# A graph-attention layer and a mixture of experts: the shared expert is computed inside the attention part

### What is the reference?

```python
# layer 0: graph attention over each tile of 128 tokens
h = layernorm(x) @ W
e = leaky_relu(h @ a[0] + (h @ a[1]).T, 0.2) + -1e9 * (1 - adj)
x = x + concat([softmax(e) @ h, h])
# layer 1: mixture of experts over all 8192 tokens
xf = layernorm(x)
shared_out = (silu(xf @ Wg.T) * (xf @ Wu.T)) @ Wd.T           # every token
affinity = sigmoid(xf @ gate_w.T)                             # 16 experts
_, sel = top_k(affinity + bias, 3)
gating = sel_aff / (sel_aff.sum(-1, keepdims=True) + 1e-09)
routed_out = sum(gating[k] * expert[sel[k]](xf))              # 3 of 16 experts
x = x + shared_out + routed_out
```

### What was edited?

The shared expert leaves the second part and becomes steps of the first part's loop, one group behind the routing. It works on the four tiles of a group at once and transposed: it takes the transposed rows that the router's logits use, splits them into high and low, and holds the weights stationary while 512 tokens move, so that the gated rows come out transposed and need no transposes for the down product. Its buffers lie over ring slots 2 and 3 and over the work buffers of the second part; the two PSUM banks that it needs come free by moving the logits and the ranks into other banks, with waits for these. Each group is stored as soon as its shared result is added. One more loop body behind the 16 (`late_groups`) does the shared expert of the last group, after the counts and before the table is read. The adjacency mask is now added by TensorE as a bfloat16 product into the scores; the one-hot and position steps are merged. The second part has only the 208 list tiles. The row indices of a tile are taken three tiles later, padding rows go to four separate sets of spare rows, one per transfer in flight, and only the first spare tile waits for the adds before it. The loads of ring slots 0 to 2 go before the first list tiles, those of 3 to 7 behind the first five.

```diff
-EARLY_STORES = TILES - 8 - 3
+EARLY_STORES = GROUPS - 4
+LATE = 1
 
 
...
     c[:, C_TILE:C_TILE + 2] = P * np.arange(2)[None, :] + p[:, None]
-    c[:, C_PAD + TAG] = TOKENS + p
+    c[:, C_PAD + TAG] = TOKENS + IN_FLIGHT * P
+    c[:, C_SPARE:C_SPARE + IN_FLIGHT] = TOKENS + P * np.arange(IN_FLIGHT)[None, :] + p[:, None]
     c[:, C_ONE:C_ONE + E] = 1.0
 
...
 
+        def over(name, at, shape, dt):
+            return nc.alloc_sbuf_tensor_at(name, shape, dt, offset=at)
+
+        group_floats = GS * P
+        slot_2 = ring_at + 4 * 2 * 2 * WX
+        sxh = over("sxh", slot_2, [P, KD, group_floats], F32R)
+        sxl = over("sxl", slot_2 + 4 * KD * group_floats, [P, KD, group_floats], F32R)
+        sgate = over("sgate", slot_2 + 8 * KD * group_floats, [P, KF, group_floats], F32)
+        shh = over("shh", work_at, [P, KF, group_floats], F32R)
+        shl = over("shl", work_at + 4 * KF * group_floats, [P, KF, group_floats], F32R)
+        shid = over("shid", work_at + 8 * KF * group_floats, [P, KF, group_floats], F32)
+        assert nc.sbuf_base >= work_at + 12 * KF * group_floats
+
+
         row_floats = ROW + -ROW % 8
         xl = [nc.alloc_sbuf_tensor_at(f"xl_{i}", [P, ROW], F32, offset=x1_at + 4 * row_floats * i) for i in range(BUFS)]
...
         p_n, p_pt, p_o = bank[4], bank[4], bank[6]
-        p_lg = bank[7][:, 0:GS * E]
-        p_rk = bank[5][:, 0:GS * E]
+        p_lg = bank[2][:, 512 - GS * E:512]
+        p_rk = bank[3][:, 512 - GS * E:512]
+        p_s = (bank[5], bank[7])
         p_xT, p_gu, p_hT, p_y = bank[0:2], bank[2:4], bank[4:6], bank[6:8]
...
+        def late_groups(eng, body):
+
+            for n in range(GROUPS, GROUPS + LATE):
+                body(n, n % 4, n // 4)
+
...
+            def store_group(g, p, r):
+
+                wait_alone(sp, s_fin[0], g + 1)
+                wait_alone(sp, s_fin[1], g + 1)
+                early = not isinstance(g, int) or g < EARLY_STORES
+                sp.dma_start(og[bass.ds(g + 0, 1)].squeeze(0), X1[:, bass.ds(4 * g, GS), :]).then_inc(
+                    s_store[0 if early else 1], 16)
+
+            stages(sp, (3, expert_weights), (-1, store_group))
 
 
...
+            for e in range(2):
+                wait(sp, s_w, 16 * e)
+                sp.dma_start(ring[:, e].bitcast(F32), split_w[e]).then_inc(s_w, 16)
+            stages(sp, (-1, store_group), groups=late_groups)
+            sp.wait_ge(s_w, 16 * 2)
+            sp.dma_start(ring[:, 2].bitcast(F32), split_w[2]).then_inc(s_w, 16)
             for i in range(X2_BUFS):
                 sp.wait_ge(s_scat[i], 16 * GROUP_SCATTERS * (GROUPS // X2_BUFS))
             sp.wait_ge(s_pad[0], 16 * (E // 2))
             sp.wait_ge(s_pad[1], 16 * (E // 2))
...
-            def store(t, u):
-
-                wait_alone(sp, s_fin, t + 1)
-                stored = s_store[1 if isinstance(t, int) and t >= EARLY_STORES else 0]
-                sp.dma_start(out[bass.ds(t + 0, 1)].squeeze(0), X1[:, bass.ds(t + 0, 1)].squeeze(1)).then_inc(stored, 16)
-
-            def step_b(j, u, r, in_b):
-                if kind(j, in_b, AHEAD) == "list":
+            for m in range(AHEAD):
+                load_tile(m, m)
+            for e in range(3, RING):
+                sp.wait_ge(s_w, 16 * e)
+                sp.dma_start(ring[:, e].bitcast(F32), split_w[e]).then_inc(s_w, 16)
...
             def copy_x2T(b, p, r):
                 act.wait_ge(s_t2, b + 1)
                 wait(act, s_lg, b)
+                wait(act, s_sxl, b)
                 nc.scalar.activation(x2T[:, 0], p_t[0][:], ACT.Copy)
                 nc.scalar.activation(x2T[:, 1], p_t[1][:], ACT.Copy).then_inc(s_x2T, 1)
+
+            def rows_high(s, p, r):
+
+                act.wait_ge(s_x2T, s + 1)
+                wait(act, s_su[1], s)
+                nc.scalar.activation(sxh[:], x2T, ACT.Copy).then_inc(s_sxh, 1)
+
+            def shared_silu(s, p, r):
+                for f in range(KF):
+                    act.wait_ge(s_sg[f], s + 1)
+                    wait(act, s_sm[f], s)
+                    nc.scalar.activation(sgate[:, f], p_s[f][:], ACT.Silu).then_inc(s_ssg[f], 1)
+
+            def gated_high(f):
+                def part(s, p, r):
+                    act.wait_ge(s_sm[f], s + 1)
+                    nc.scalar.activation(shh[:, f], shid[:, f], ACT.Copy).then_inc(s_shh[f], 1)
+                return part
 
             def split_next(e, p, r):
                 split_high(later(e, 1), p, r)
...
-            stages(act, (0, copy_x2T), (3, norm1), (0, exp_logits), (2, exp_scores), (3, copy_xnT), (1, guess2),
-                   (3, split_next), (2, copy_probT), (4, guess1), (3, copy_h), (1, norm2), (4, split_shared),
-                   (3, slope), by_four=(norm2,))
+            high0, high1 = gated_high(0), gated_high(1)
+            stages(act, (0, copy_x2T), (-1, shared_silu), (3, norm1), (0, exp_logits), (2, exp_scores), (3, copy_xnT),
+                   (1, guess2), (3, split_next), (-1, high0), (2, copy_probT), (-1, high1), (4, guess1), (3, copy_h),
+                   (1, norm2), (0, rows_high), (4, split_shared), (3, slope), by_four=(norm2,))
+            stages(act, (-1, shared_silu), (-1, high0), (-1, high1), groups=late_groups)
...
-            def norm_shared(t, u):
-
-                wait(act, s_tx, t - 3)
-                nc.scalar.activation(xs[u % 4][:], X1[:, bass.ds(t + 0, 1)].squeeze(1), ACT.Identity,
-                                     bias=ln2[:, bass.ds(t + 0, 1), 1], scale=ln2[:, bass.ds(t + 0, 1), 0]).then_inc(s_xsh, 1)
...
-            nc.vector.tensor_scalar(mask[:], mask[:], NEG, None, ALU.mult).then_inc(s_prep, 1)
+            nc.vector.tensor_scalar(mask[:], mask[:], NEG / SLOPE, None, ALU.mult).then_inc(s_prep, 1)
...
                 dve.wait_ge(s_att[0], b + 1)
-                nc.vector.tensor_tensor(att[:], att[:], mask[:].unsqueeze(1).to_broadcast([P, GS, P]),
-                                        ALU.add).then_inc(s_att[1], 1)
-
-            def attention2(b, p, r):
-
-                dve.wait_ge(s_att[1], b + 1)
-                nc.vector.tensor_reduce(nmax[:], att[:], AX_X, ALU.max, negate=True).then_inc(s_att[2], 1)
+                nc.vector.tensor_reduce(nmax[:], att[:], AX_X, ALU.max, negate=True).then_inc(s_att[1], 1)
...
                 dve.wait_ge(s_rt[5], a + 1)
-                iota = cs[:, C_IOTA:C_IOTA + E].unsqueeze(1).to_broadcast([P, TOP, E])
-                for j in range(GS):
-                    last = nc.vector.tensor_tensor(onehot[:, j], topf[:, j].unsqueeze(2).to_broadcast([P, TOP, E]),
-                                                   iota, ALU.is_equal)
-                last.then_inc(s_rt[6], 1)
+                iota = cs[:, C_IOTA:C_IOTA + E].unsqueeze(1).unsqueeze(1).to_broadcast([P, GS, TOP, E])
+                nc.vector.tensor_tensor(onehot[:], topf[:].unsqueeze(3).to_broadcast([P, GS, TOP, E]),
+                                        iota, ALU.is_equal).then_inc(s_rt[6], 1)
...
             def positions0(a, p, r):
 
                 dve.wait_ge(s_rk, a + 1)
-                nc.vector.tensor_tensor(rankb[:], p_rk.rearrange("p (j e) -> p j e", j=GS),
-                                        cs[:, C_BASE:C_BASE + E].unsqueeze(1).to_broadcast([P, GS, E]),
-                                        ALU.add).then_inc(s_pos[0], 1)
+                rank = p_rk.rearrange("p (j e) -> p j e", j=GS).unsqueeze(2).to_broadcast([P, GS, TOP, E])
+                nc.vector.tensor_tensor(selpos[:], onehot[:], rank, ALU.mult).then_inc(s_pos[0], 1)
 
             def positions1(a, p, r):
                 dve.wait_ge(s_pos[0], a + 1)
-                for j in range(GS):
-                    last = nc.vector.tensor_tensor(selpos[:, j], onehot[:, j],
-                                                   rankb[:, j].unsqueeze(1).to_broadcast([P, TOP, E]), ALU.mult)
-                last.then_inc(s_pos[1], 1)
+                nc.vector.tensor_reduce(posf[:], selpos[:], AX_X, ALU.add).then_inc(s_pos[1], 1)
 
             def positions2(a, p, r):
+
                 dve.wait_ge(s_pos[1], a + 1)
-                nc.vector.tensor_reduce(posf[:], selpos[:], AX_X, ALU.add).then_inc(s_pos[2], 1)
-
-            def positions3(a, p, r):
-
-                dve.wait_ge(s_pos[2], a + 1)
-                nc.vector.tensor_copy(pos[p][:], posf[:].rearrange("p j k -> p (j k)")).then_inc(s_pos[3], 1)
+                nc.vector.scalar_tensor_tensor(pos[p][:], topf[:].rearrange("p j k -> p (j k)"), float(REGION),
+                                               posf[:].rearrange("p j k -> p (j k)"), ALU.mult,
+                                               ALU.add).then_inc(s_pos[2], 1)
+
+            def rows_low(s, p, r):
+
+                dve.wait_ge(s_sxh, s + 1)
+                nc.vector.tensor_tensor(sxl[:], x2T, sxh[:].bitcast(F32), ALU.subtract).then_inc(s_sxl, 1)
+
+            def shared_gated(f):
+                def part(s, p, r):
+                    dve.wait_ge(s_su[f], s + 1)
```

(155 more changed lines are left out.)

176 lines of the change are left out of this document (71 added, 105 removed).

### What does the profiler show before the change?

One profiled execution on the slowest core, in us unless ns is written; L12 is line 12 of the kernel. 1 busy time (PEld: TensorE's weight loads), 2 busy tenths in 40 slices (PEclk: granted clock), 3 DMA queues, 4 the chain that ended last, 5 costly groups with the idle time before them and its releaser, 6 DMA issues.

```text
span 1098.1 us, 27155 instructions
## 1 busy us (share of the span) xinstructions
PE 910.9 (83%) x5663; PEld 799.3 (73%) x5664; DVE 629.5 (57%) x2274; ACT 559.5 (51%) x1571; POOL 561.1 (51%) x445
## 2 busy tenths in 40 slices
PE   2568777567543999999999999999999987989990
PEld 2457666556532888888888888888888876877880
DVE  3379877788843555655555555555555543535550
ACT  3467766567521555554555555555555543444550
POOL 2117888877777000000566666656656633727552
PEclk9886777778755999999999999999999999999996
DMA  7836757576537674112666666776666678756652
GB/s 258 285 140 234 264 204 246 184 265 227 202 108 179 231 252 145 48 52 89 116 109 105 105 107 109 162 160 109 109 104 105 107 194 236 113 130 105 101 76 25
DMA packets 91582, 167.37 MB, mean 152 GB/s; under 512 B 12688, under 2 KB 76944, under 8 KB 87440
## 3 DMA queue, kind: packets, MB, share of 16 engines
q0 software_dynamic: 41728, 62.65, 31.6%
q1 hardware_dynamic: 48656, 103.10, 28.0%
q10 hardware_dynamic: 1152, 1.12, 0.5%
HBM read 76.66 MB, written 90.16 MB: 152 GB/s over the span
## 4 chain that ended last, share of the span: by engine, by line
PE 58%; POOL 16%; DMA 12%; issue 8%; DVE 3%; POOLq 1%; ACTq 1%; ACT 1%; DVEq 0%
PE bank L1174 16%; PE bank L1176 16%; PE bank L1175 16%; POOL lists L495 14%; DMA out<-ysb,dest 8%; PE bank L1192 5%; PE bank L1156 5%; DMA X<-in_x 4%; POOL X L504 2%; ACTq L377 0%; DVE st L813 0%; POOLq L511 0%; PE bank L1128 0%; ACTq L378 0%; PE bank L1143 0%
## 5 line engine op out<-in xcount | busy, mean ns | idle before, releaser
L531 POOL DMA_INDIRECT out<-ysb,dest x208 | 323.5, 1555 | 408.1 <-DVE dest L997 297.6
L664 ACT ACTIVATE hTh<-bank 128x256 fp32r<-128x256 f32 x272 | 104.6, 385 | 293.7 <-PE bank L1192 293.7
L495 POOL DMA_INDIRECT lists<-ring,pos x192 | 202.0, 1052 | 74.1 <-issue 55.8
L1174 PE MATMUL bank<-ring,xTh 128*128 x416 | 183.1, 440 | 18.4 <-DVE xTl L1001 18.4
L1007 DVE TENSOR_TENSOR hTl<-bank,hTh 128x256 fp32r<-128x256 f32 x272 | 115.4, 424 | 93.5 <-ACT hTh L664 92.6
L1176 PE MATMUL bank<-ring,xTh 128*128 x416 | 165.8, 399 | 0.0
L1175 PE MATMUL bank<-ring,xTl 128*128 x416 | 165.0, 397 | 0.0
L997 DVE CAST dest<-xl 128x1 int32<-128x1 f32 x208 | 32.0, 154 | 214.3 <-issue 171.7
L1174 PE MATMUL bank<-ring,hTh 128*128 x416 | 135.1, 325 | 0.3 <-DVE hTl L1007 0.3
L659 ACT ACTIVATE xTh<-bank 128x256 fp32r<-128x256 f32 x272 | 104.8, 385 | 58.1 <-PE bank L1156 58.1
L1001 DVE TENSOR_TENSOR xTl<-bank,xTh 128x256 fp32r<-128x256 f32 x272 | 114.9, 422 | 12.2 <-ACT xTh L659 12.2
(11 more groups left out here) (148 smaller groups left out, 1811.4 us busy)
## 6 DMA issues: line engine op xcount, KB each, us to landing
xl<-lists SPq DMA_DIRECT2D x208, 136.5 KB, 2.5
split_w<-ring SPq DMA_DIRECT2D x16, 1536.0 KB, 6.7
ring<-split_w SPq DMA_DIRECT2D x16, 1536.0 KB
ring<-in_weights SPq DMA_DIRECT2D x17, 768.0 KB, 8.7
X<-in_x POOLq DMA_DIRECT2D x16, 512.0 KB, 4.9
out<-X SPq DMA_DIRECT2D x64, 128.0 KB, 1.7
out<-ysb,dest POOLq DMA_INDIRECT x208, 3.8
lists<-ring,pos POOLq DMA_INDIRECT x192
```

The lines of the kernel that those rows point to most:

```text
L495: nc.gpsimd.indirect_dma_start(out=lists, out_offset=bass.IndirectOffsetOnAxis(ap=pos[p][:, i:i + 1], axis=0), in_=x2[p][:, j, :], in_offs ...
L531: nc.gpsimd.indirect_dma_start(out=rows, out_offset=bass.IndirectOffsetOnAxis(ap=dest[u][:, 0:1], axis=0), in_=ysb[u][:], in_offset=None, ...
L664: nc.scalar.activation(hTh[:, u % 2].rearrange("p k t -> p (k t)"), p_hT[u % 2][:, 0:FF], ACT.Copy).then_inc(s_hh, 1)
L1174: nc.tensor.matmul(dst, xh, wh, start=first, stop=False)
```

### What were the times without the change?

| | |
|---|---|
| median of 3 executions | 1102.75 us (1099.2 to 1102.94) |
| the profiled execution | 1099.85 us, its span 1098.1 us, mean granted clock 0.906 |
| TensorE matmuls busy | 910.9 us (83%) |
| VectorE / ScalarE / GpSimd busy | 629.5 / 559.5 / 561.1 us |
| chain that ended last | PE 58%, GpSimd 16%, DMA 12%, issue 8%, VectorE 3% |
| DMA | 167.37 MB, mean 152 GB/s |

### What did the forecast say?

Attention loop: VectorE with 17.4 us of instructions and 3 us of gaps, four engines near 85%, pitch 21.5 us. Sum: 1099 - 163 - 20 - 8 + 62 + 19 + 18 = 1007, given as 1005 us, range 965 to 1048.

### Faster or slower?

New time over old: 1.0054, so slower.

The changed kernel takes 1106.09 us (median of 20 runs, 1103.48 to 1110.06) against 1100.53 us for the kernel before (20 runs). The ratio is 1.0054, with a 95% interval of 1.0042 to 1.0067: slower by half a per cent. The prediction was 1005 us.

What follows compares the result with a forecast made beforehand.

Steps and rivals of the forecast that it cites:

- The 163 us: Second part: 64 shared-expert tiles of 2.55 us removed, all on the path, minus 163 us.
- 19 us for the last group's shared work, the pads and the first list tile: Start of the lists: this work, standing before the table or once hidden, is now open, plus 19 us.
- 18 us because the sixth list tile is asked for only behind the loads of weights: Start of the lists: the tile after the first five waits behind five ring loads of 6.5 us each, plus 18.
- The adds that wait for each other at the end: Behind TensorE's last tile: six spare-tile adds in sequence, 4.4 us each, of which some 20 us go.
- the stalls in the middle of the lists: Lists: stalls where the row index waited for an old add, perhaps 8 us removed.
- the pitch: Attention loop: a group takes 21.5 us instead of 17.6, 16 times 3.9 us, plus 62 us.
- The 85%: Attention loop: four engines near 85% busy, from which a pitch of 21.5 us was taken.
- The rival that it named: Attention loop: VectorE, ScalarE, TensorE wait in turn, TensorE at half clock; pitch 28 us, plus 166, about 1110 us; slower: 0.03.
- table loads: ScalarE in the attention loop: two table loads of 1.28 us a group, besides about 3.3 us of added work.

### Why was the prediction wrong?

**The main cause.** Moving the shared expert into the attention loop removed 64 tiles of 2.55 us, 163 us, from the second part, and put 154 us into the first: the changed kernel takes 1106.1 us, and with only the shared steps left out of its loop it takes 952.2 us. So of the whole saving about 9 us were left, and the weight loads that used to hide behind the removed stage, with other new idle time of TensorE at the start of the lists, took 43 us; the end of the lists gave 21 us back. The attention part could not take the work in its gaps. The pitch, which is the time from one group to the next, went from 17.5 to 27.3 us in the middle of the loop, and the table of the lists was ready 148 us later.

**What was right.** The 163 us were on the path, and a list tile costs 2.55 us in both kernels. Idle time around the start of the lists was foreseen, at half its size: 19 us for the last group's shared work, the pads and the first list tile, and 18 us because the sixth list tile is asked for only behind the loads of weights. That is 37 us together; measured are 35 us ahead of the table and 43 us behind it. The mechanism of the second is right, but seven loads of 6.4 to 10.2 us stand one after another, not five. With the first two loads put ahead of the wait for the table and the last five spread over the tile requests, the kernel took 1084.5 us instead of 1106.1, so about 21 us of this were a matter of place in SyncE's queue. The adds that wait for each other at the end were predicted at -20 us and gave -10, since three of the six are still there; the stalls in the middle of the lists were predicted at -8 us and gave -11.

**The step that failed: the pitch.** The prediction added up each engine's instructions, found four engines near 85%, and took 21.5 us, plus 62 us in all; it allowed 3 us of gaps for VectorE and nothing for engines that wait for each other in turn. The 85% was also not what its own figures and the trace before give: of 21.5 us, TensorE would have had about 90%, VectorE 81%, ScalarE 79% and GpSimd 65%. In the trace no engine is near full at 27.3 us: ScalarE is busy 22.0 us of it, TensorE 19.8, VectorE 18.7 (forecast: 17.4). Yet ScalarE has only one long wait in a turn, 4.5 us for TensorE's score sums, which stand behind the down products, so it is at work or in that wait for 26.5 of the 27.3 us. What sets the pitch is a loop of waits through three engines: TensorE's products, VectorE's sum and split, ScalarE's step up to the copy of h, TensorE's ranks and products again. Each engine runs its steps in a fixed order, so a wait in one holds up work of other groups behind it. The 15 steps from the first group to the last took 368 us instead of 255, which is the +113 us to set against 62; the time from the last addition to the table gives another 35 us (30 to 65), because the last group's shared work has its own chain of product, Silu, product and split behind the routing. The prediction had counted the latter within its 19 us. Against its sum of 1007 us the pitch term is 51 us short (113 for 62), the terms around the start of the lists 41 us (78 for 37), and the savings in and behind the lists were 7 us too large (21 for 28): 99 us, the whole distance to 1106. The rival that it named, engines waiting for each other in turn at a pitch of 28 us, is what happened, and it was given a chance of only 0.03. That its time of 1110 us was 4 us off is in part luck: it took 166 us for the pitch over 16 groups, where the loop gave 113, and 37 us around the start of the lists, where the trace shows 78. The half clock in that rival came in part: the mean granted clock was 0.87 over 150 to 330 us, since in each turn TensorE ran nearly all of its 24 down products at half clock, 0.21 us each. In the turn looked at they take 4.9 us inside the loop (267.25 to 272.13 us); in the run that combines the three edits named below, at full clock, 0.12 us each and 3.1 us together (211.55 to 214.66 us).

**The term that was mis-sized: table loads.** A table load is ScalarE's change to another set of activation functions, 1.28 us. Two a group were counted. There are six, 7.7 us of ScalarE's 22.0, and the 5.1 us of the four uncounted ones are the whole distance from the 16.9 us that the prediction's figures give for ScalarE. The kernel before asks once, at its start, for a table set with both logarithm and exponential, and loads none in the loop. After a Silu the exponential of the logits loads one set, and then each logarithm and each exponential of both layernorms loads its own. With that one request repeated behind the Silu, two loads a group were left and the kernel took 1073.5 us, 32 us less. That is the largest gain of a single edit that leaves out none of the work, and by itself it turns the change from 0.5% slower to 2.3% faster. The Trainium skill, in "ScalarE: Activation LUTs", section "Table sets: the hidden batching unit", states that the set natural_log_exp_and_others holds both functions, and advises batching by set; the trace agrees, with no load between 100 and 300 us before and two a group once the set is asked for.

**Why no single edit gives the rest.** Taking 5.1 us of loads out of ScalarE's step lowered the pitch by 2.7 us, since ScalarE then waited 3.3 us a group for VectorE. Placing the shared expert's down product behind the score sums took most of ScalarE's 4.5 us wait away and made the kernel 10 us slower alone (1115.7 us), since VectorE's sum came late. With both edits and the loads of weights moved the kernel took 1026.7 us, and its table was ready 25 us earlier than with only the four table loads taken out. The order of the steps and the clock, at full speed in that run and at a mean of 0.91 in the other, may both have a part in this, and no run separates them. At 22.9 us a group, VectorE, TensorE and ScalarE are busy 19.1, 18.7 and 17.3 us. How much of the remaining 5.4 us over the kernel before is VectorE's work and how much is still the order of the steps was not separated. With one product instead of three the kernel took 1069.0 us, but its clock fell at the same time, so TensorE's share stays open too.

### What carries over to other kernels?

Busy shares do not price work put into a software pipeline whose engines wait for each other in a fixed order: follow one turn of the chain of waits, insert the new steps there, and ask which step of another group stands behind each new wait. Before a new activation function goes into a loop, write down which table set each call in the loop will find loaded. Look at the granted clock inside one turn and not only at its mean: work that follows a wait can run at half clock, as the down products did here. When a stage goes away, list the transfers that ran beside it; they do not go away with it.

### What was not expected of the hardware?

A table load costs its 1.28 us and little more: in the changed kernel an ACTIVATE ends at 280.81 us, the load begins at 280.83 and ends at 282.11, and the next ACTIVATE, the exponential of the logits, begins at 282.13 us. The Trainium skill, in "ScalarE: Activation LUTs", section "What ACT_TABLE_LOAD costs", gives about 1283 ns for the load and 1380 ns more for a drain; the load's duration agrees, and no such drain is seen here.

TensorE's granted clock did not go with its busy time. Over 150 to 330 us TensorE was busy 130.3 us in the changed kernel, with 846 matmuls, and 130.2 us with one product instead of three, with 688, at mean clocks of 0.87 and 0.67. In the run of all three edits it was busy 147.1 us with 1033 matmuls at 1.00. So leaving out two thirds of the shared products lowered the pitch and the clock together: TensorE's busy time in a turn fell only from 19.8 to 18.4 us.
